# A vision tower on eight cores: weight splits placed by tables, dense blocks in pairs, both norms' roots applied in the copies

## The chip, the cores and the metric

One Trainium2 chip, eight of its cores, one program on all of them. Each core computes one image of the batch, so the cores share the memory but exchange nothing. The metric is the device time of the slowest core in microseconds.

## The reference, cut to what matters

```python
h = tok_ref(x)                                  # 64 patches of 16 x 16 x 3, 192 wide, + b + position, class row
h = concat([cls_tok, h], axis=1)                # 66 rows
h = h + attn_ref(layernorm(h))
h = h + ffn_ref(layernorm(h))

# attn_ref: 12 heads of 16, complex queries and keys
sr = (qr @ kr.T + qi @ ki.T) * scale
si = (qi @ kr.T - qr @ ki.T) * scale
ctx = softmax(sqrt(sr * sr + si * si)) @ v

# ffn_ref: L = 4 layers, F = 768, 12 heads of 64, relative bias
for i in range(L):
    nx = t5_layer_norm(h, ln1[i])               # w * x * rsqrt(mean(x * x) + eps)
    attn = softmax(heads(nx @ q[i]) @ heads(nx @ k[i]).T + bias)
    h = h + (attn @ heads(nx @ v[i])) @ o[i]
    nx = t5_layer_norm(h, ln2[i])
    y = relu(nx @ wi[i]) @ wo[i]                # the dense block
    if i in (1, 3):                             # 8 experts, each row uses its best two
        y = y + sum(cw[:, e] * (gelu(nx @ w1[e]) @ w2[e]) for e in range(8))
    h = h + y
return t5_layer_norm(h, ln_f)
```

All of it is in float32.

## The kernel before, in words

Each engine has a program of its own, written out by hand, and waits on semaphores; an engine works strictly in the order of its program. The 66 rows lie on 66 partitions, the 192 columns are cut into 128 and a tail of 64.

**The front.** TensorE multiplies the patches (six matrix products) after warm-up products on zeros (`warmth`), VectorE adds base rows and takes mean and variance, GpSimd takes the root of the variance (`inverse_root`, a sum and a power of -0.5), VectorE makes the normalized rows, TensorE transposes them (`x_transposes`) and multiplies by the complex weights in wc_sb. ScalarE and VectorE copy q, k and swapped k out and transpose them through TensorE; the scores' squares, roots, maximum, exponentials and context follow. The sum with h is normalized the same way (second root) and is the input of the first layer.

**The weights.** 52 matrices of 128 x 1152 numbers (576 KB each) come from memory one after another, issued by the SP queue (L320) into eight raw slots; two of these are tokw and wc_sb, which first hold the patch weights and the complex weights. A transfer into a slot waits until the matrix that was there has been split (`low_done`). To multiply in float32 from rounded parts, each matrix is split: ScalarE copies it to a rounded high part (`high_parts`, the copy at L748), and VectorE or GpSimd subtracts that from the raw to get the low part (`low_parts`, L273). A high part waits until the matrix has landed and the products that read its split slot ten matrices earlier are done (`weight_read`). GpSimd subtracts for the odd numbers over 1, VectorE for the even. Where in an engine's order a copy or a subtraction stands is written as a limit: `high_parts(split_at, first - 1)` makes all parts up to that number.

**A layer.** Transposes of h_pad (tp<-ident,h_pad), then xT_hi and xT_lo; ScalarE squares h for its mean square, GpSimd takes the root; products for q and k of six heads (q_tok copied by VectorE at L1012, k_tok by ScalarE at L751), then the other six, transposes (qkT), scores, shift by the row maximum, Exp (L829), v, context (ctxT), o products, the sum into h_pad (L1031), transposes again, and the dense block: `half_rows_in` for one half of 768 and then the other, hid, its transposes in two parts, products with the high parts of hid and with the low ones (hidT_hi, hidT_lo, L919). In layers 1 and 3 eight experts follow, two matrices each, their results added by VectorE (L954). `rows_main` and `rows_rest` are the paired form, in which two column halves alternate; the attention and the experts use it, the dense blocks of layers 0 and 2 don't.

## Time and profile before

| | us |
|---|---|
| median of 3 runs | 211.3 (210.17 to 211.49) |
| profiled execution | 211.44 |
| its span, slowest core (core 3) | 209.8 |
| outside the span | 1.64 |
| spans of cores 0 to 7 | 200.4, 207.1, 201.5, 209.8, 205.6, 206.9, 204.8, 204.1 |

A span runs from a core's first instruction to its last. Times inside are counted from the start of the span of the core named. A row of the timeline merges instructions of one kind that follow each other; the duration is from the first one's start to the last one's end.

### The profile page before, as it was taken

The numbers are of one execution on the slowest core, as the hardware profiler recorded it, in microseconds if no ns is written. First come the engines' busy times: TensorE is split into PE (matmuls) and PEld (weight loads), VectorE is DVE, ScalarE is ACT, GpSimd is POOL, SyncE is SP. The second block draws the span as 40 slices with busy tenths as digits, with TensorE's granted clock in tenths as the row PEclk, the third lists the DMA queues.
The fourth block names the chain that finished last, engine by engine and source line by source line (L and its number), as shares of the span: only waits on it lengthen the run. The fifth ranks groups of instructions, "written<-read, shape, count | busy, mean of one in ns | idle before, by whom it ended". The sixth has DMA issues, their size and how long they took to land.

```text
span 209.8 us, 4679 instructions; the slowest of 8 cores (200.4 to 209.8 us)
## 1 busy us (share of the span) xinstructions
PE 189.4 (90%) x1500; PEld 123.6 (59%) x1500; DVE 122.2 (58%) x265; ACT 115.7 (55%) x191; POOL 96.4 (46%) x72
## 2 busy tenths in 40 slices
PE   6779978998899889999999888899889999999991
PEld 2322525475455656677788746564647656887890
DVE  0122676237664262689999852662724467999762
ACT  0052479746426554499866655824184649995300
POOL 5010303493104910159999984001088012999901
PEclk9975599699999987999999999959999999999997
DMA  5985999430482630248899992029309005670000
GB/s 116 273 282 94 283 312 338 148 116 0 157 313 96 196 145 0 61 178 261 276 319 321 340 397 116 0 58 383 105 21 322 19 12 214 191 262 3 0 3 13
DMA packets 9837, 35.38 MB, mean 169 GB/s; under 512 B 1957, under 2 KB 2195, under 8 KB 9813
## 3 DMA queue, kind: packets, MB, share of 16 engines
q1 hardware_dynamic: 9813, 35.07, 51.2%
q8 instruction: 13, 0.21, 0.4%
q14 instruction: 11, 0.09, 0.1%
HBM read 35.01 MB, written 0.06 MB: 167 GB/s over the span
## 4 chain that ended last, share of the span: by engine, by line
PE 58%; DMA 10%; issue 10%; ACT 8%; DVE 6%; POOL 4%; SPq 1%; POOLq 0%; DVEq 0%; ACTq 0%
PE big L394 40%; PE sc L394 11%; DMA raw<-weights 8%; PE tp L471 4%; ACT split L748 3%; POOL split L273 3%; DVE split L273 2%; DMA tokw<-weights 2%; ACT v_tok L751 1%; PE tp L476 1%; DVE hidT_lo L919 1%; POOL bias_split L369 1%; PE tp L394 1%; DVE shift L1016 1%; ACT k_tok L751 1%
## 5 line engine op out<-in xcount | busy, mean ns | idle before, releaser
L273 POOL TENSOR_TENSOR split<-raw,split 128x1152 fp32r<-128x1152 f32 x19 | 61.4, 3252 | 7.4 <-DVE cw L942 6.7
L748 ACT ACTIVATE split<-raw 128x1152 fp32r<-128x1152 f32 x40 | 44.9, 1160 | 4.3 <-DMA raw<-weights 4.1
L273 DVE TENSOR_TENSOR split<-raw,split 128x1152 fp32r<-128x1152 f32 x21 | 38.8, 1849 | 2.9 <-POOL rstd L341 1.0
L394 PE MATMUL big<-split,xT_hi 128*66 128x384 f32 (+1 forms) x192 | 36.5, 354 | 0.1
L340 POOL TENSOR_SCALAR rstd<-ms 66x1 f32<-66x1 f32 x9 | 1.9, 215 | 65.6 <-ACT sq L778 65.5
L394 PE MATMUL big<-split,hidT_hi 128*66 128x192 f32 x240 | 26.1, 257 | 0.3
L394 PEld LDWEIGHTS big<-split,hidT_hi 128*66 128x66 f32 x240 | 21.9, 137 | 5.3 <-issue 5.0
L394 PEld LDWEIGHTS big<-split,xT_hi 128*66 128x66 f32 (+1 forms) x192 | 16.3, 135 | 13.8 <-issue 11.7
L394 PE MATMUL big<-warm 128*128 128x512 bf16 x59 | 19.8, 460 | 4.2 <-POOL warm L343 1.7
L273 POOL TENSOR_TENSOR split<-wc_sb,split 128x1152 fp32r<-128x1152 f32 x6 | 20.5, 3411 | 6.6 <-DVE cw L942 6.6
L394 PE MATMUL big<-split,xT_lo 128*66 128x384 f32 (+1 forms) x96 | 21.8, 343 | 0.0
L394 PE MATMUL big<-split,hidT_lo 128*66 128x192 f32 x120 | 14.4, 253 | 1.0 <-DVE hidT_lo L919 1.0
L1012 DVE TENSOR_SCALAR q_tok<-big,rstd 66x384 f32<-66x384 f32 x8 | 4.9, 614 | 16.9 <-PE big L394 16.9
L751 ACT ACTIVATE xT_hi<-tp,feat_sb 128x66 fp32r<-128x66 f32 x8 | 2.5, 316 | 22.0 <-PE tp L464 17.5
L853 ACT ACTIVATE hid<-big,rstd 66x384 f32<-66x384 f32 x20 | 10.6, 574 | 5.4 <-PE big L394 5.4
L1057 DVE CAST hidT_hi<-tp 128x198 fp32r<-128x198 f32 x36 | 11.3, 353 | 3.3 <-PE tp L471 3.3
L919 DVE TENSOR_TENSOR hidT_lo<-tp,hidT_hi 128x198 fp32r<-128x198 f32 x40 | 12.6, 351 | 0.0
L394 PEld LDWEIGHTS big<-split,hidT_lo 128*66 128x66 f32 x120 | 11.6, 137 | 1.6 <-issue 1.6
L471 PE MATMUL tp<-ident,hid 66*128 66x66 f32 x120 | 11.6, 227 | 0.8 <-DVE hidT_lo L919 0.8
L394 PEld LDWEIGHTS big<-warm 128*128 128x128 bf16 x59 | 5.4, 111 | 11.6 <-issue 10.0
L394 PEld LDWEIGHTS big<-split,xT_lo 128*66 128x66 f32 (+1 forms) x96 | 9.5, 136 | 4.2 <-issue 2.0
L394 PE MATMUL sc<-split,xT_hi 128*66 128x384 f32 (+1 forms) x64 | 11.7, 352 | 0.0
(157 smaller groups left out, 294.6 us busy)
## 6 DMA issues: line engine op xcount, KB each, us to landing
raw<-weights SPq DMA_DIRECT2D x40, 576.0 KB, 6.2
tokw<-weights SPq DMA_DIRECT2D x6, 576.0 KB, 4.9
wc_sb<-weights SPq DMA_DIRECT2D x6, 576.0 KB, 6.0
o_raw<-weights SPq DMA_DIRECT2D x4, 576.0 KB, 8.3
wc_sb<-wcomplex SPq DMA_DIRECT2D x1, 768.0 KB, 7.4
tokw<-tok_w SPq DMA_DIRECT2D x2, 288.0 KB, 4.7
bias<-bias_rows SPq DMA_DIRECT2D x1, 204.2 KB
patch_sb<-patches SPq DMA_DIRECT2D x1, 198.0 KB, 2.8
```

Of the source, the lines that this page charges most:

```text
L273: engine.tensor_tensor(w[:, 1, :], raw[m % RAW_SLOTS][:, 0:SLOT], w[:, 0, :].bitcast(F32), ALU.subtract).then_inc(lo_ready[parity], 1)
L369: nc.gpsimd.tensor_tensor(bias_split[:, 1], bias[:, :], bias_split[:, 0].bitcast(F32), ALU.subtract).then_inc(bias_ready, 1)
L394: return nc.tensor.matmul(out_ap, lhsT, rhs, start=first, stop=last, **kw)
L471: last = nc.tensor.transpose(bank_ap[:, n * S:(n + 1) * S], src[:, j * 128:(j + 1) * 128], ident[0:S, 0:S])
L476: last = nc.tensor.transpose(tp[g][0:S, j * S:(j + 1) * S], prob[:, g, j, :], ident[0:S, 0:S])
L748: return nc.scalar.activation(dst, src, ACT.Copy)
L751: return nc.scalar.activation(dst, src, ACT.Identity, scale=scalar)
L853: nc.scalar.activation(hid[n % 2][:, b * HALF:(b + 1) * HALF], hid_banks(e)[b][0:S, 0:HALF], ACT.Gelu if e else ACT.Relu, scale=rstd[:, k: ...
L919: return nc.vector.tensor_tensor(dst, whole, hi.bitcast(F32), ALU.subtract)
L1012: nc.vector.tensor_scalar(tok["q"][:, half * HALF:(half + 1) * HALF], big[2 * half][0:S, 0:HALF], rstd[:, k:k + 1], None, ALU.mult).then_i ...
L1016: nc.vector.tensor_reduce(shift[:, half].rearrange("p (b j) -> p b j", b=2), scores(half)[0:S, :, 0:HP * S].rearrange("p b (j n) -> p b j ...
L1057: nc.vector.tensor_copy(hi[:, part_of[part], :], tiles(tp[part])).then_inc(hTd_ready, 1)
```

## The change

- **Tables.** `LOW_BY_POOL` says which low parts GpSimd makes (36 of 52, before 25). `POOL_LOWS`, `DVE_LOWS`, `HIGHS` and the `LAST_` pairs give for each layer the limits at each place. New places on ScalarE are after each half's qkT copy, after each exponential, and after ctxT; GpSimd waits for the second `diag_ready` of the layer (the inverse sums of its second half) before its second group. In the experts no high part is made in the turn before the last. In the front the high parts go up to number 6, not 7, before layer 0's transposes are read.
- **Dense blocks in pairs.** Layers 0 and 2 use `rows_in`; both transposes of hid stand first, then all high products, then all low ones; VectorE has no subtraction between them.
- **The roots of both norms.** The rows that are transposed are only centred. The first root is applied in the copies of q, k, swapped k and v. For the second, GpSimd works out the mean square from variance and root, and gives one factor for the copies after it; VectorE scales h.
- **The embedding.** The bias row is no longer a product on TensorE but a sum on VectorE ahead of time; the patch weights come in three parts; the relative bias' product stands first.
- **q and k side by side** in the complex projection: both main products, then both tails, v before the transposes, q's transposes first.
- **The maximum** is taken from the roots, so that it needs no root of its own. Function tables are loaded by a one-element activation (`table_of`): Sqrt at the start, Exp after the roots and at the start of layer 2.
- Counts of warm-up products change; the gate's products are put in another order.

```diff
+LOW_BY_POOL = {m for m in range(len(SPLITS)) if 3 <= m < 14 or 27 < m < 40 or m % 2 and m > 14}
+
+POOL_LOWS = ((6, 8, 10), (13, 14, 14), (32, 34, 36), (39, 40, 40))
+DVE_LOWS = (3, 15, 28, 41)
+HIGHS = ((8, 9, 10, 12, 13, 14), (15, 16, 17, 18, 18), (32, 33, 34, 36, 37, 38), (39, 40, 41, 43, 43))
+LAST_LOWS, LAST_HIGHS = (29, len(SPLITS)), (32, len(SPLITS))
...
 
         def low_by(m):
 
-            return m % 2 if m > 1 else 0
+            return int(m in LOW_BY_POOL)
...
             sp.dma_start(patch_sb[:, :, :], patches).then_inc(in_tok[0], 16)
-            for part in range(2):
-                ks = slice(part * PATCH_K // 2, (part + 1) * PATCH_K // 2)
+            for part in range(3):
+                ks = slice(part * PATCH_K // 3, (part + 1) * PATCH_K // 3)
                 sp.dma_start(tokw_sb[:, ks, :], tok_w[:, ks, :]).then_inc(in_tok[part], 16)
+                if part == 0:
+                    sp.dma_start(buckets_sb[:, :], buckets).then_inc(in_bias, 16)
...
-            sp.dma_start(buckets_sb[:, :], buckets).then_inc(in_bias, 16)
...
+            done(nc.gpsimd.tensor_scalar(ms[:, 1:2], mv[:, 1, 1:2], rstd_ln[:, 1:2], rstd_ln[:, 1:2], ALU.mult, ALU.mult))
+            done(inverse_root(rstd[:, 1:2], ms[:, 1:2], EPS_RMS))
+            nc.gpsimd.tensor_tensor(rstd[:, 1:2], rstd[:, 1:2], rstd_ln[:, 1:2], ALU.mult).then_inc(rstd_ready, 1)
...
+                    if k > 1:
+                        pool.wait_ge(ms_ready, k - 1)
+                        inverse_root(rstd[:, k:k + 1], ms[:, k:k + 1], EPS_RMS).then_inc(rstd_ready, 1)
...
+                        split_at = low_parts(nc.gpsimd, pool, 1, split_at, POOL_LOWS[layer][0])
+                        pool.wait_ge(diag_ready, 2 * (layer + 1))
+                        split_at = low_parts(nc.gpsimd, pool, 1, split_at, POOL_LOWS[layer][1])
+                    else:
+                        split_at = low_parts(nc.gpsimd, pool, 1, split_at, POOL_LOWS[layer][2])
+                if layer in MOE_LAYERS:
+                    i = MOE_LAYERS.index(layer)
+                    pool.wait_ge(cw_ready, i + 1)
+                    for e in range(blocks_of(layer)):
+                        split_at = low_parts(nc.gpsimd, pool, 1, split_at, min(ahead(layer, e), LAST_LOWS[i]))
...
-            warmth(11, big[0])
...
+            warmth(6, big[0])
+            pe.wait_ge(in_bias, 16)
+            mm(tp[1][0:H, 0:BIAS_COLS], rel_sb[:, :], oneh_sb[:, :], True, True).then_inc(bias_full, 1)
+            warmth(2, big[0])
...
+            last.then_inc(emb_full, 1)
+
+            warmth(6, big[0])
+            pe.wait_ge(consts_ready, 1)
             pe.wait_ge(bias_cols_ready, 1)
-            warmth(5, big[0])
             x_transposes(0, x0_pad)
+            warmth(2, big[0])
...
+            mm(big[1][0:S, 0:2 * D], x0T[:, 0, :], wc_sb[:, 2 * D:4 * D], True, False)
+            mm(big[0][0:S, 0:2 * D], x0T[:, 0, :], wc_sb[:, 0:2 * D], True, False)
             pe.wait_ge(xd_ready, 1)
-            mm(big[1][0:S, 0:2 * D], x0T[:, 0, :], wc_sb[:, 2 * D:4 * D], True, False)
...
+            pe.wait_ge(qa_ready, 1)
+            tiles_T(tp[0], tok["q"], range(CT)).then_inc(qT_full, 1)
...
-            warmth(4, big[3])
+            warmth(5, big[3])
...
-            pe.wait_ge(root_ready, 4)
+            pe.wait_ge(sub_ready, 1)
             warmth(2, big[3])
             pe.wait_ge(sub_ready, 2)
-            warmth(4, big[3])
+            warmth(1, big[3])
...
+                    warmth(4, big[0])
                     pe.wait_ge(cvar_ready, 2)
...
-                    pe.wait_ge(rstd_ready, 2)
-                    warmth(2, big[0])
+                    warmth(1, big[0])
...
-                    warmth(2, sc[0])
+                    pe.wait_ge(hid_d_ready, layer + 1)
+                    tiles_T(tp[1], hid[n % 2], seconds).then_inc(hT_full, 1)
                     parts = weight("w2", layer)
                     pe.wait_ge(hTa_ready, 2 * dense_before(layer) + 1)
                     rows_out_high(bank_ap, hi, parts, firsts)
-                    pe.wait_ge(hid_d_ready, layer + 1)
-                    tiles_T(tp[1], hid[n % 2], seconds).then_inc(hT_full, 1)
+                    pe.wait_ge(hTa_ready, 2 * dense_before(layer) + 2)
+                    rows_out_high(bank_ap, hi, parts, seconds)
...
-                    warmth(1, sc[0])
-                    pe.wait_ge(hTa_ready, 2 * dense_before(layer) + 2)
-                    rows_out_high(bank_ap, hi, parts, seconds)
...
-                    w1, banks = weight("w1", layer), hid_banks(0)
-                    half_rows_in(k, banks[0], w1, 0, hid_full)
-                    half_rows_in(k, banks[1], w1, 1, hid_full)
+                    rows_in(k, hid_banks(0), weight("w1", layer), hid_full)
...
+            def table_of(function):
+
+                nc.scalar.activation(table_bait[:, 1:2], table_bait[:, 0:1], function)
...
+            scaled(tok["q"][:, 0:2 * D], big[0][0:S, 0:2 * D], rstd_ln[:, 0:1]).then_inc(qa_ready, 1)
...
-
-                act.wait_ge(max_ready, g + 1)
-                nc.scalar.activation(mx[:, g], mx[:, g], ACT.Sqrt, scale=1.0 / DC).then_inc(root_ready, 1)
+            table_of(ACT.Exp)
...
-            split_at = high_parts(split_at, 8)
+            split_at = high_parts(split_at, 7)
...
+                if layer:
+                    mean_square(k)
+                if layer - 1 in MOE_LAYERS:
+                    table_of(ACT.Exp)
+                split_at = high_parts(split_at, HIGHS[layer][0])
...
+                    split_at = high_parts(split_at, HIGHS[layer][1])
...
+                    split_at = high_parts(split_at, HIGHS[layer][2])
...
-                split_at = high_parts(split_at, first)
+                split_at = high_parts(split_at, HIGHS[layer][3])
...
-                split_at = high_parts(split_at, first + 1)
+                split_at = high_parts(split_at, HIGHS[layer][4])
...
+                    if layer not in MOE_LAYERS:
+                        split_at = high_parts(split_at, HIGHS[layer][5])
+                    elif e != blocks_of(layer) - 2:
+                        split_at = high_parts(split_at, min(ahead(layer, e), LAST_HIGHS[MOE_LAYERS.index(layer)]))
...
-                    out, twice(src[:, cols]), mv[:, i, 0:1], rstd_ln[:, i:i + 1], ALU.subtract, ALU.mult))
+                    out, twice(src[:, cols]), mv[:, i, 0:1], None, ALU.subtract))
...
+            bias_columns()
+            dve.wait_ge(in_rows, 16)
+            done(nc.vector.tensor_tensor(base_sb[:, :], base_sb[:, :], tokb_sb[:, :], ALU.add))
...
+            nc.vector.tensor_scalar(tok["k"][:, 0:2 * D], big[1][0:S, 0:2 * D], rstd_ln[:, 0:1], None, ALU.mult).then_inc(kd_ready, 1)
...
-                dve.wait_ge(root_ready, 2 * (g + 1))
+                dve.wait_ge(root_ready, g + 1)
+                nc.vector.tensor_reduce(mx[:, g], prob[:, g], AX_X, ALU.max).then_inc(max_ready, 1)
+                dve.wait_ge(max_ready, g + 1)
                 nc.vector.tensor_tensor(prob[:, g], prob[:, g], bcast(mx[:, g], S), ALU.subtract).then_inc(sub_ready, 1)
...
+                if layer == 0:
+                    dve.wait_ge(rstd_ready, 2)
+                    done(nc.vector.tensor_scalar(h[:, :], h[:, :], rstd_ln[:, 1:2], None, ALU.mult))
                 dve.wait_ge(rstd_ready, k + 2)
-                split_at = low_parts(nc.vector, dve, 0, split_at, first - 7)
...
-                split_at = low_parts(nc.vector, dve, 0, split_at, first - 3)
...
-                    split_at = low_parts(nc.vector, dve, 0, split_at, first - 1)
+                split_at = low_parts(nc.vector, dve, 0, split_at, DVE_LOWS[layer])
...
-                        split_at = low_parts(nc.vector, dve, 0, split_at, first - 1)
...
-                        if part == 0 and layer not in MOE_LAYERS:
-                            split_at = low_parts(nc.vector, dve, 0, split_at, first + 1)
+                    if layer not in MOE_LAYERS:
+                        add_block(layer, e)
...
-                        split_at = low_parts(nc.vector, dve, 0, split_at, ahead(layer, min(e, blocks_of(layer) - 2)))
...
+                    if layer in MOE_LAYERS and e < blocks_of(layer) - 2:
+                        split_at = low_parts(nc.vector, dve, 0, split_at, ahead(layer, e))
```

## Rows read from the trace of the kernel before

**Rows 1.** The page: the chain by engine, and the granted clock in 40 slices.
```profile
PE 58%; DMA 10%; issue 10%; ACT 8%; DVE 6%; POOL 4%; SPq 1%; POOLq 0%; DVEq 0%; ACTq 0%
...
PEclk9975599699999987999999999959999999999997
```

**Rows 2.** The view of cores: span and mean granted clock.
```profile
core 3: 209.8 us, clock 0.929
```

**Rows 3.** Core 3 by windows: window, length, busy of five engines, clock, DMA.
```profile
12.70:26.30 13.60, 12.94 (x49) 4.91 (x50) 4.89 (x7) 6.24 (x10) 1.89 (x1) 0.50 0.75 203
```

**Rows 4.** Timeline of core 3, front: start, duration, engine, line, operation, idle before.
```profile
25.00 0.93 PE L394 MATMUL sc<-kT,qkT 32*66 32x132 f32 x6
...
33.79 3.26 ACT L748 ACTIVATE split<-raw 128x1152 fp32r<-128x1152 f32 x3
...
36.95 1.15 ACT L748 ACTIVATE split<-tokw 128x1152 fp32r<-128x1152 f32 x1
...
38.07 0.60 DVE L912 TENSOR_SCALAR h_pad<-h,mv,rstd_ln 66x128 f32<-66x128 f32 x2 [1.19 <-POOL rstd_ln L341]
...
39.37 0.32 ACT L751 ACTIVATE xT_hi<-tp,feat_sb 128x66 fp32r<-128x66 f32 x1 [0.21 <-PE tp L464]
```

**Rows 5.** Timeline of core 0, the same two steps.
```profile
20.07 0.56 PE L394 MATMUL sc<-kT,qkT 32*66 32x132 f32 x6
...
33.77 0.32 ACT L751 ACTIVATE xT_hi<-tp,feat_sb 128x66 fp32r<-128x66 f32 x1 [0.17 <-PE tp L464]
```

**Rows 6.** Core 3's transfer of m = 6: its issue, and us to landing.
```profile
19.59 0.73 SPq L320 DMA_DIRECT2D tokw<-weights  x1
...
tokw<-weights SPq DMA_DIRECT2D x1, 576.0 KB, 12.6
```

**Rows 7.** Timeline of core 3, end of layer 0's attention and its dense block.
```profile
51.88 2.17 PE L394 MATMUL big<-o_raw,ctxT 128*66 128x192 f32 x12
...
53.70 1.35 DVE L273 TENSOR_TENSOR split<-tokw,split 128x1152 fp32r<-128x1152 f32 x1
...
55.39 0.25 PE L464 MATMUL tp<-ident,h_pad 66*128 66x66 f32 x1 [0.70 <-DVE h_pad L1031]
...
58.78 0.70 PE L394 MATMUL big<-split,xT_lo 128*66 128x384 f32 x2
...
61.66 1.34 DVE L273 TENSOR_TENSOR split<-raw,split 128x1152 fp32r<-128x1152 f32 x1
...
64.54 0.22 PE L464 MATMUL tp<-ident,h_pad 66*128 66x66 f32 x1
```

**Rows 8.** Timeline of core 3, layer 1's first q and k.
```profile
65.42 3.26 ACT L748 ACTIVATE split<-raw 128x1152 fp32r<-128x1152 f32 x3
...
67.33 0.62 DVE L1012 TENSOR_SCALAR q_tok<-big,rstd 66x384 f32<-66x384 f32 x1 [1.57 <-PE big L394]
...
68.58 0.56 ACT L751 ACTIVATE k_tok<-big,rstd 66x384 f32<-66x384 f32 x1
...
69.29 0.37 PE L471 MATMUL tp<-ident,k_tok 66*128 66x66 f32 x3 [0.82 <-ACT k_tok L751]
```

**Rows 9.** Timeline of core 3, layer 2's first exponential.
```profile
131.10 1.28 ACT L829 ACT_TABLE_LOAD   x1 [0.36 <-PE sc L394]
...
132.40 0.50 ACT L829 ACTIVATE prob<-sc 66x396 f32<-66x396 f32 x1
```

**Rows 10.** Timeline of core 3, end of layer 1's experts.
```profile
114.47 1.17 ACT L748 ACTIVATE split<-raw 128x1152 fp32r<-128x1152 f32 x1 [1.95 <-DMA raw<-weights]
...
116.53 0.56 PE L471 MATMUL tp<-ident,hid 66*128 66x66 f32 x6 [0.76 <-DVE hidT_lo L919]
...
119.03 2.52 DVE L273 TENSOR_TENSOR split<-raw,split 128x1152 fp32r<-128x1152 f32 x1 [0.53 <-ACT split L748]
...
122.55 0.25 PE L464 MATMUL tp<-ident,h_pad 66*128 66x66 f32 x1 [0.76 <-DVE h_pad L954]
```

**Rows 11.** Timeline of core 3, two subtractions on GpSimd in layer 0.
```profile
41.08 5.27 POOL L273 TENSOR_TENSOR split<-raw,split 128x1152 fp32r<-128x1152 f32 x2
```

## Prediction of the time

> **What bounds the kernel now.** I read the chain that ended last, then the cores, then the slowest core's timeline from stage to stage. In the chain TensorE holds 58%, and 10% each go to transfers and to issue [rows 1]: no engine is full from end to end, and what an edit is worth depends on the stage. Each stage starts when the two transposes of the normalized rows run (tp from h_pad), so I measure from one such transpose to the next. On core 3, the slowest [rows 2], TensorE ran from 12.70 to 26.30 us at a granted clock of 0.50, the 1.2 GHz level [rows 3]; core 0 ran that part at full clock and reaches its first scores at 20.07 against 25.00, and its first xT_hi at 33.77 against 39.37 [rows 4, 5]. The profiled run took 211.44 us, 1.64 more than its longest span; the median is 211.3, so the profile is a fair stand-in. I add 1.6 to the span that I arrive at.
>
> **A. The front.** Roots of both norms go into the copies, the product of the second root is taken on GpSimd from var times the squared root, the score roots need no second root of a maximum, the Exp table is loaded early. On the path before, the rows wait 1.19 us for GpSimd's root ahead of the second pair of transposes [rows 4]; the first norm has a like wait. These go. With both shortened chains the transposes alone could come near 30.5 on core 3: scores some 6 us earlier (no wait for the root, q's transposes first, three stretches of warm-up shorter), then 0.75 less in the chain of exponentials and 1.1 in the norm. But what is next late is not on that chain. ScalarE works in order, and ahead of x_main(1) the program has it copy weights up to m = 6 (it was 7). The fifth of these transfers after the pause, into tokw, is issued at 19.59 and lands 12.6 us later, at 32.2 [rows 6]. I see nothing that brings it forward: the SP queue passes the bias rows' round trip only when the weights queued ahead of it have landed. The copy of m = 6 takes 1.15 [rows 4], so xT_hi starts at 33.4 rather than 39.37: **-6.0**. Bounds: -3 (the landing late and the clock low, below) and -9 (no landing in the way, 30.5). Before, three copies from 33.79 and one at 36.95 [rows 4] stood behind the landings without hurting, as x_main came at 39.37; that cover is gone, which is why I stop at 6.0.
>
> **B. Layer 0 after attention.** The o products end at 54.05, but the sum into h_pad waits behind a subtraction that VectorE began at 53.70 and ended at 55.05; the transposes wait 0.70 for it [rows 7]. The tables move that subtraction to GpSimd: **-0.9**, between -0.7 (that wait) and -1.0 (55.05 less 54.05).
>
> **C. Dense blocks in pairs**, layers 0 and 2. From the transposes at 55.39 to the last first-matrix product at 59.48 are 4.09 us [rows 7]. The paired form is already there for q and k of layer 1: from 64.54 [rows 7] to the q copy at 67.33 [rows 8] are 2.79. That saves 1.3. Then from 59.48 to the next transposes at 64.54 are 5.06, in which VectorE works a split of 1.34 that began at 61.66 ahead of the second low part [rows 7]; without it the low part is ready when its copy is. What this is worth lies between 0 (other products fill) and 1.34; I take 0.6, as the last low products before had only that to wait for and ran behind the high ones by about so much. **-1.9 per layer, -3.8 together**, bounds -2.6 and -5.3. The whole hidden row is now complete before its transposes, and VectorE's half of hid follows ScalarE's by nothing, so no new wait is added there.
>
> **D. The copy of k behind splits.** In layer 1 q_tok starts at 67.33, but ScalarE is in three weight copies from 65.42 to 68.68 and starts k_tok at 68.58; TensorE waits 0.82 for it [rows 8]. The tables leave fewer copies there and put the others inside the attention (after each qkT copy, after exp, after ctxT). I take -1.0 for layers 1, 2 and 3 each, between 0.82 and the 1.25 by which q_tok is ahead: **-3.0**. What the moved copies cost: the one after the first qkT copy holds up k_tok's second half by 1.15 less the 0.6 that ScalarE was idle there, and TensorE by about 0.35; so **+1.4** in four layers (0 if the second half has slack, 2.2 if the whole 0.55 shows).
>
> **E. The Exp table.** In layer 2 the load of 1.28 stands between the shifted scores and the first exponential; it starts at 131.10, and the exponential follows at 132.40 [rows 9]. It moves to the layer's start. TensorE has other products meanwhile, so I take a third: **-0.45**, bounds 0 and -1.28. The Trainium skill, "ScalarE: Activation LUTs", section "What ACT_TABLE_LOAD costs", states about 1283 ns for the load and 1380 ns more of drain, 2.66 us in all; the trace agrees with the first and shows the exponential 0.02 after the load, no drain. By the page's sum the load at the start of layer 2 would end after k's copy is due and layer 2 would be 1.0 longer, the total 198 instead of 197.
>
> **F. End of layer 1's experts.** ScalarE waits 1.95 for a landing and then copies weights at 114.47, ahead of the last hidden rows; TensorE idles 0.76 at 116.53. VectorE begins a split of 2.52 at 119.03, ahead of the last two sums, and the transposes at 122.55 wait 0.76 [rows 10]. The tables leave no copy of a weight in front of the last hidden rows, and drop the last VectorE split: **-1.5** (0.76 twice), bounds 0 and -2.5. The eight experts of layers 1 and 3 are bound by TensorE's own products and stay; so does the tail.
>
> **G. Edits taken at nothing.** GpSimd takes 36 of 52 subtractions where it had 25. Two of its subtractions took 5.27 [rows 11] against VectorE's 1.35 [rows 7]. It waits for the second diag_ready of a layer before the next two, and queued behind them is the second norm's root (VectorE's and ScalarE's copies wait for that): 5.3 after diag_ready is about where the mean square is ready, so I see between 0 and 1 us per layer, and take nothing. The copies of q, k and v gain an operand; a copy of that form and width takes 0.56 in all [rows 8], so the operand adds less than that, and the landing of A covers it. Tails side by side, the embedding's bias moved off TensorE, the gate's order: none to half a microsecond, hidden by the landing of A.
>
> **Sum.** -6.0 -0.9 -3.8 -3.0 +1.4 -0.45 -1.5 = -14.25; 209.8 - 14.25 = 195.55, and with 1.6 outside: **197 us**. Core 1 by the same terms comes near 194, so core 3's kind stays the last.
>
> **Rivals.**
> R1, nothing holds the front: the weights land earlier than I read, as SP's queue gets free sooner, or fewer half-clock stretches. Then A is -9, and the time 194 or less. For it: the bias columns are ready earlier. Against: 12.6 us of landing is queue, not issue. Chance 0.15.
> R2, the clock: warm-up products are cut at the start (11 to 6), and TensorE has little to do while ScalarE waits for m = 6. The whole front is then at the lower level, as on core 3 already, and the first products of layer 0 with it. With scores 3 us earlier than 25.00, the same 14.4 after them and 1.85 less there, xT_hi comes at 34.5 in place of 33.4, and I allow up to 3 more for layer 0's first products; if the scores come no earlier at all, xT_hi is at 37.5: 198 to 203. For it: TensorE ran at half clock in that stretch on core 3 [rows 3]; the row of granted clock shows another dip, at the start of layer 0, slice 8 [rows 1], after the idle end of the front. The Trainium skill, "TensorE: Matmul & The Clock Gate", section "What's actually happening", says that the throttled state is the default and activity releases it; by that rule this rival would hold on more cores than before, and the rows agree as far as the dip goes. Chance 0.18.
> R3, the moved copies merely delay other steps on ScalarE, which has the same 52 copies to do: D is nil, and the time is 200. For it: the engine is the same. Against: three copies in one go are what the row shows [rows 8]. Chance 0.08.
> R4, slower: ScalarE is in order, and at the twelve new places inside the four attentions a copy can block on a transfer, since GpSimd's slower subtractions free raw slots later. One such wait is in the trace, 1.95 us [rows 10]. It decides from the point at which the twelve average 1.2 us each, which takes back the 14.25; at 1.5 each it gives 197 + 18 = 215. Against: that wait is the longest of its kind that I found, and it lies among the experts, each of which uses up two weights, not in an attention. Chance 0.02.
> R5, the change does not do what it says: VectorE's freed time is not on any path, C falls to its lower bound, A is held by the clock. 209 to 212. Chance 0.02.
>
> **How the numbers follow.** Forecast 0.55 (195 to 199), R1 0.15, R2 0.18, R3 0.08, R4 and R5 0.02 each. A measurement of this kernel can tell about 1%, 2.1 us, from no change. Faster by over 1%: all but R4 and R5, 0.96; within 1%: 0.02; slower: 0.02. The range for 8 in 10 reaches down to 191 (R1 with C and F at their better ends) and up to 203 (R2's end).
>
> **What would show it.** A: xT_hi of layer 0 just after the copy of m = 6, at 33 to 34 on core 3; if it starts well before the landing, R1. C: 7.2 from dense transposes to the next layer's, from 9.15. D: k_tok within 0.2 of q_tok. E: no table load after layer 2's first scores. F: no split before the last sums of layer 1. R2: a granted clock of 0.50 into layer 0's first products on most cores. R4: ScalarE waits for transfers between qk and ctxT. I am wrong if SP's queue moves the landings, if GpSimd's subtractions are late for the products that read them, or if TensorE's clock falls in the new gap.

## The result, and the profile after

The changed kernel takes 193.39 us (median of 4 runs, 192.80 to 195.73) where the kernel before takes 211.27 (210.17 to 211.49): ratio 0.915, 95% interval 0.905 to 0.926. The profiled execution took 192.8, its slowest core 191.1, so 1.7 lie outside the span, as before. Forecast were 197, with 191 to 203. In the first, second and eleventh experiment the profiled execution was itself a long one, so of those three traces the sizes of steps are taken from cores at full clock or from what all eight cores show alike.

The page of core 6, now the slowest: the chain by engine, and the granted clock in 40 slices.

```profile
PE 70%; DMA 12%; SPq 4%; issue 4%; POOL 3%; DVE 3%; ACT 2%; POOLq 0%; ACTq 0%; DVEq 0%
...
PEclk9999696579999999999999999999999999999999
```

TensorE's part of the chain rose from 58% to 70% [rows 1], and behind the ninth slice the clock doesn't fall any more. Two cores in the view of cores (span, mean clock), against [rows 2]:

```profile
core 3: 188.9 us, clock 0.982
...
core 6: 191.1 us, clock 0.963
```

Stage by stage, from one pair of transposes of h_pad to the next (the first from the start to xT_hi), the slowest core of each:

| stage | before, core 3 | after, core 6 | difference | forecast |
|---|---|---|---|---|
| start to first xT_hi | 39.37 | 33.84 | -5.5 | -6.0 (A) |
| to the end of layer 0's attention | 16.02 | 17.56 | +1.5 | -0.55 (B, D's price) |
| layer 0, dense | 9.15 | 7.21 | -1.9 | -1.9 (C) |
| layer 1, attention | 18.08 | 15.60 | -2.5 | -0.65 (D) |
| layer 1, dense and experts | 39.93 | 37.48 | -2.45 | -1.5 (F) |
| layer 2, attention | 19.94 | 15.57 | -4.4 | -1.1 (D, E) |
| layer 2, dense | 9.13 | 6.97 | -2.2 | -1.9 (C) |
| layer 3, attention | 16.59 | 15.87 | -0.7 | -0.65 (D) |
| layer 3, rest | 41.62 | 41.00 | -0.6 | 0 |
| sum | 209.83 | 191.10 | -18.7 | -14.25 |

The table sets core 3 before against core 6 after, and core 3 had lost the clock from 12.70 to 26.30 [rows 3]; after, no core's clock falls ahead of 18.0. Until the end of its work core 0's clock fell once in the kernel before (31.2 to 34.6) and once in the changed one (18.0 to 24.9). Its span fell from 200.4 to 187.2, by 13.2, of which 1.8 lie ahead of xT_hi (33.77 to 31.99).

The front on core 6, in the columns of [rows 4]:

```profile
18.92 0.56 PE L410 MATMUL sc<-kT,qkT 32*66 32x132 f32 x6 [0.23 <-ACT kT L747]
...
31.37 0.32 PE L466 MATMUL tp<-ident,h_pad 66*128 66x66 f32 x1
...
32.77 1.16 ACT L744 ACTIVATE split<-tokw 128x1152 fp32r<-128x1152 f32 x1 [1.12 <-DMA tokw<-weights]
...
33.84 0.30 ACT L747 ACTIVATE xT_hi<-tp,feat_sb 128x66 fp32r<-128x66 f32 x1
...
34.28 1.52 PE L410 MATMUL big<-split,xT_hi 128*66 128x384 f32 x4 [1.63 <-ACT xT_hi L747]
```

ScalarE waits 1.12 for the landing of number 6, copies it, and makes xT_hi at its end, 2.5 after the transposes: the end of term A, step by step. On all eight cores xT_hi starts as that copy ends, 0.4 to 3.1 after the transposes. TensorE stands idle for 1.63 until xT_hi is there, and its window (columns as in [rows 3]) shows the clock around that:

```profile
30.05:40.29 10.24, 8.61 (x32) 4.55 (x30) 3.42 (x8) 4.75 (x7) 9.05 (x9) 0.50 1.00 329
```

Layer 0's first products, from 34.28 on, run at the 1.2 GHz level until 40.29. That is the +1.5 in the table's second row. On core 6 the clock had fallen at 30.05, ahead of that idle time; on core 5, where TensorE was idle for 2.85 at the same place, it fell at 34.45, within the idle time. Cores 0 and 4, at full clock from 25 on, take 15.8 and 15.9 from transposes to transposes there, where core 6 takes 20.0.

Layer 2's start and the end of layer 1 on core 6, against [rows 9] and [rows 10]:

```profile
108.15 0.40 DVE L959 SCALAR_TENSOR_TENSOR h_pad<-big,cw,h_pad 66x192 f32<-66x192 f32 x1
...
111.69 0.22 PE L466 MATMUL tp<-ident,h_pad 66*128 66x66 f32 x1
...
112.68 1.28 ACT L770 ACT_TABLE_LOAD   x1
...
113.97 0.20 ACT L770 ACTIVATE table_bait<-table_bait 1x1 f32<-1x1 f32 x1
...
114.48 0.61 DVE L1022 TENSOR_SCALAR q_tok<-big,rstd 66x384 f32<-66x384 f32 x1 [1.57 <-PE big L410]
114.50 0.58 ACT L747 ACTIVATE k_tok<-big,rstd 66x384 f32<-66x384 f32 x1 [0.32 <-PE big L410]
```

No subtraction stands ahead of the last sums, the table is loaded while TensorE works on q and k, and k_tok starts with q_tok.

### The profile page after: what moved, and what is told of

The parts are those of the page before. It is cut to its first block, busy times and chain, and to the rows that moved or that the text cites. A ratio compares the mean times of both kernels' runs of the same rounds, so it can differ in the third digit from the quotient of the medians.

```text
span 191.1 us, 4662 instructions; the slowest of 8 cores (187.0 to 191.1 us)
## 1 busy us (share of the span) xinstructions
PE 174.9 (91%) x1489; PEld 119.7 (63%) x1489; DVE 108.6 (57%) x256; ACT 116.3 (61%) x190; POOL 121.5 (64%) x84
## 4 chain that ended last, share of the span: by engine, by line
PE 70%; DMA 12%; SPq 4%; issue 4%; POOL 3%; DVE 3%; ACT 2%; POOLq 0%; ACTq 0%; DVEq 0%
PE big L410 49%; PE sc L410 13%; PE tp L473 7%; DMA tokw<-weights 6%; DMA bias_rows<-bias_cols 5%; POOL split L281 2%; SPq L329 2%; DVE shift L1026 1%; ACT v_tok L747 1%; SPq L307 1%; DVE rc L928 1%; PE tp L478 1%; PE tp L468 1%; DVE inv_diag L1030 0%; PE tp L410 0%
## 5 line engine op out<-in xcount | busy, mean ns | idle before, releaser
L281 POOL TENSOR_TENSOR split<-raw,split 128x1152 fp32r<-128x1152 f32 x27 | 81.2, 3029 | 10.2 <-DVE cw L947 6.1
L744 ACT ACTIVATE split<-raw 128x1152 fp32r<-128x1152 f32 x40 | 45.4, 1161 | 4.2 <-DMA raw<-weights 4.2
L281 DVE TENSOR_TENSOR split<-raw,split 128x1152 fp32r<-128x1152 f32 x13 | 26.3, 2027 | 2.2 <-POOL rstd L350 1.0
L410 PE MATMUL big<-split,hidT_hi 128*66 128x192 f32 x240 | 25.5, 255 | 0.8 <-ACT hidT_hi L744 0.8
L281 POOL TENSOR_TENSOR split<-wc_sb,split 128x1152 fp32r<-128x1152 f32 x6 | 18.2, 3032 | 8.1 <-DVE cw L947 6.0
L410 PE MATMUL big<-warm 128*128 128x512 bf16 x56 | 19.1, 470 | 1.9 <-POOL warm L352 1.7
L410 PE MATMUL big<-split,hidT_lo 128*66 128x192 f32 x120 | 13.9, 252 | 0.0
L924 DVE TENSOR_TENSOR hidT_lo<-tp,hidT_hi 128x198 fp32r<-128x198 f32 x40 | 12.5, 353 | 2.0 <-ACT hidT_hi L744 2.0
L1022 DVE TENSOR_SCALAR q_tok<-big,rstd 66x384 f32<-66x384 f32 x8 | 4.9, 613 | 14.6 <-PE big L410 14.6
L281 POOL TENSOR_TENSOR split<-tokw,split 128x1152 fp32r<-128x1152 f32 x3 | 7.9, 2643 | 6.9 <-DVE inv_diag L1030 6.9
L473 PEld LDWEIGHTS tp<-ident,hid 66*128 66x128 f32 x120 | 9.6, 142 | 2.8 <-issue 2.6
```

The lines of the kernel that those rows point to most:

```text
L281: engine.tensor_tensor(w[:, 1, :], raw[m % RAW_SLOTS][:, 0:SLOT], w[:, 0, :].bitcast(F32), ALU.subtract).then_inc(lo_ready[parity], 1)
L410: return nc.tensor.matmul(out_ap, lhsT, rhs, start=first, stop=last, **kw)
L473: last = nc.tensor.transpose(bank_ap[:, n * S:(n + 1) * S], src[:, j * 128:(j + 1) * 128], ident[0:S, 0:S])
L744: return nc.scalar.activation(dst, src, ACT.Copy)
L924: return nc.vector.tensor_tensor(dst, whole, hi.bitcast(F32), ALU.subtract)
L1022: nc.vector.tensor_scalar(tok["q"][:, half * HALF:(half + 1) * HALF], big[2 * half][0:S, 0:HALF], rstd[:, k:k + 1], None, ALU.mult).then_i ...
```

## The experiments

All are edits of the changed kernel; all times in us, median and range, ratio to the kernel before with its interval.

**1. Fewer copies ahead of layer 0.**

```diff
-            split_at = high_parts(split_at, 7)
+            split_at = high_parts(split_at, 5)
```

> Edit: in the front ScalarE copies high parts only up to number 4 before layer 0's transposes are read (limit 5 in place of 7); numbers 5 and 6 move behind xT_hi, to the start of layer 0. Theory (term A of the prediction: the copy of number 6, held by its landing, sets xT_hi of layer 0): xT_hi on ScalarE no longer starts at the end of the copy of number 6 (32.8 to 34.5 in the changed kernel) but within 0.5 us of the transposes (31.4 to 33.2), 0.8 to 2.7 earlier by core; the three copies now ahead of k_tok still wait for landings up to 34 to 35, so k_tok may lose some of it; span 189.5 to 191 in place of 191.1, time near 192. Rival (the landing is not what holds layer 0, its clock or its products are): xT_hi moves, but the transposes at the end of layer 0's attention do not, 193.4 as before; or slower by up to 1 us as k_tok waits for number 7.

193.02 (190.97 to 196.33), 0.919 [0.890, 0.948]: no gain that can be told. On all eight cores xT_hi now follows the transposes by 0.32 to 0.41, as term A has it; on core 6:

```profile
31.60 0.22 PE L466 MATMUL tp<-ident,h_pad 66*128 66x66 f32 x1
...
31.92 0.32 ACT L747 ACTIVATE xT_hi<-tp,feat_sb 128x66 fp32r<-128x66 f32 x1 [2.89 <-PE tp L468]
...
35.30 0.56 ACT L747 ACTIVATE k_tok<-big,rstd 66x384 f32<-66x384 f32 x1
```

So the copy that waits for the landing did set xT_hi. But the copies now stand between xT_hi and k_tok, and on core 0 TensorE waited 1.64 for k_tok, behind the copy of number 7: the same wait, one step on.

```profile
35.66 0.37 PE L473 MATMUL tp<-ident,k_tok 66*128 66x66 f32 x3 [1.64 <-ACT k_tok L747]
```

On cores 0 and 5, with waits of 1.64 and 2.64 there, the clock was at 0.50 for the next 17 us; they are the slowest. Cores 2 and 6, which waited 0.48, ended at 187.7.

**2. Copies back at the start of the layers.**

```diff
-HIGHS = ((8, 9, 10, 12, 13, 14), (15, 16, 17, 18, 18), (32, 33, 34, 36, 37, 38), (39, 40, 41, 43, 43))
+HIGHS = ((9, 9, 9, 10, 11, 12), (15, 15, 15, 16, 17), (35, 35, 35, 36, 37, 38), (41, 41, 41, 43, 43))
```

> Edit: the high parts go back from the places inside the attention to the start of each layer (three copies ahead of k_tok in layers 1 to 3), all else as in the changed kernel. Theory 1 (term D): k_tok starts 1.2 us after q_tok in layers 1, 2 and 3, TensorE idles 0.8 there, the attention of each is 0.65 longer than 15.6 and 15.9: span +2.0, time 195.4. Theory 2 (D and the clock: the idle time at k_tok is what let the clock fall inside layers 1 and 2 before): besides that, a stretch of granted clock 0.50 comes back in the attention of layer 1 or 2 on several cores, costing 1 to 3 us on those: 196 to 198. Rival (the place of the copies is indifferent, ScalarE has the same work): 193.4.

208.31 (203.79 to 209.96), 0.980 [0.967, 0.994]: most of the gain is gone. On core 2, at full clock from layer 0's products on, layer 1's attention takes 16.39 and layer 3's 16.69, against 15.6 and 15.9: +0.8 each, all cores alike, with the wait of [rows 8] back to the hundredth:

```profile
59.88 0.56 ACT L747 ACTIVATE k_tok<-big,rstd 66x384 f32<-66x384 f32 x1
...
60.59 0.37 PE L473 MATMUL tp<-ident,k_tok 66*128 66x66 f32 x3 [0.82 <-ACT k_tok L747]
```

Layer 2, where the table load now stands ahead of three copies, takes 17.9 on the cores at full clock, +2.3. TensorE waits 2.32 for k_tok there. Five cores show a stretch at 0.50 in it and take 22.9 to 24.3; layer 0, whose copies moved too, has such stretches on five cores as well. In the fastest of the ten executions the slowest core took 202.1, 10 more than core 2 here, so the lower clock isn't that of one execution. So D's size holds (0.8 net, 0.65 forecast), the copies' place is not indifferent, and the clock comes on top.

**3. No early load of the Exp table.**

```diff
-                if layer - 1 in MOE_LAYERS:
-                    table_of(ACT.Exp)
```

> Edit: the early load of the Exp table at the start of layer 2 is left out, so that the load comes at the first exponential again. Prediction's term E: layer 2's attention is 0.45 longer than its 15.6. Second reading (from core 0, where layer 2 fell by 2.0 against 0.8 and 0.7 in layers 1 and 3): the whole load shows, 1.2 longer, 16.8; time 194.6. With a drop of the clock in layer 2 on some cores, up to 3 more. Rival (the load is covered either way): 193.4.

196.23 (194.79 to 196.94), 0.937 [0.920, 0.954]: 2.8 over the changed kernel. Cores 0 and 4 take 16.4 for layer 2's attention, +0.8 on 15.6. The six others take 18.0 to 19.4, each with a stretch at half clock there; core 5's window:

```profile
122.40:129.20 6.80, 6.80 (x41) 4.63 (x38) 1.35 (x5) 3.13 (x5) 5.20 (x2) 0.50 0.42 130
```

Layer 2 of the kernel before had such stretches on five of its cores (1, 2, 3, 5 and 7), core 3's 6.8 long, in the same place; the changed kernel's trace has none there. So the load's 1.28 costs 0.8 by itself and 1.6 to 3 through the clock. How the two hang together is not shown: in the 8 us ahead of each of the six falls TensorE's longest wait was 0.35. Nor does the early load always keep the clock: of the 88 core profiles in the eleven traces with it and with the copies of layers 1 to 3 spread, four have such a stretch in layer 2 (two in experiment 1, one each in 7 and 12). One thing I can't explain: layer 3's attention is 0.27 shorter here.

**4. The gate's products in the old order.**

```diff
-                        mm(tp[1][0:S, 0:EXPERTS], x[0:TAIL, 1, :], gate_split[0:TAIL, part, i, 1, :], n == 0, False)
-                    for n, (x, part) in enumerate(products):
-                        last = mm(tp[1][0:S, 0:EXPERTS], x[:, 0, :], gate_split[:, part, i, 0, :], False, n == 2)
+                        mm(tp[1][0:S, 0:EXPERTS], x[:, 0, :], gate_split[:, part, i, 0, :], n == 0, False)
+                        last = mm(tp[1][0:S, 0:EXPERTS], x[0:TAIL, 1, :], gate_split[0:TAIL, part, i, 1, :], False, n == 2)
```

> Edit: the gate's six products in the old order (128 rows and 64 rows in turn) instead of the three of 64 rows and then the three of 128. The prediction took this edit at nothing. Theory from the two traces (the first products of expert 1 start 3.54 us after the transposes before and 2.97 after): each change between heights costs, so layers 1 and 3 are 0.57 longer each, 37.5 becomes 38.05 and the last 41.0 becomes 41.5; time 194.5. Rival (the 0.57 came from elsewhere, as from ScalarE's copies at that place): no change, 193.4.

195.95 (194.83 to 197.15), 0.936 [0.914, 0.957]. Layer 1's second half takes 38.02 to 38.11 on all cores against 37.5, layer 3's 41.53 to 41.61 against 40.9 to 41.0: +0.6 each, as expected. Old order, core 3, from transposes at 72.54:

```profile
75.18 0.67 PE L410 MATMUL tp<-gate_split,xT_hi 128*66 128x8 f32 x4
75.78 0.37 PE L410 MATMUL tp<-gate_split,xT_lo 128*66 128x8 f32 x2
76.08 0.91 PE L410 MATMUL sc<-split,xT_hi 128*66 128x384 f32 x4
```

New order in the changed kernel, core 6, from transposes at 74.21:

```profile
76.76 0.22 PE L410 MATMUL tp<-gate_split,xT_hi 64*66 64x8 f32 x2
76.84 0.20 PE L410 MATMUL tp<-gate_split,xT_lo 64*66 64x8 f32 x1
76.97 0.28 PE L410 MATMUL tp<-gate_split,xT_hi 128*66 128x8 f32 x2
...
77.17 0.89 PE L410 MATMUL sc<-split,xT_hi 128*66 128x384 f32 x4
```

Six products of 8 columns take 0.90 in turn and 0.41 sorted by height, which is the number of rows multiplied over (from the first one's start to the next products). The Trainium skill, "TensorEngine Tiling (Array Packing)", section "Key Properties", says that a change of tiling mode drains the engine; the trace agrees that a change costs: with five changes in place of one the six products take 0.49 more, some 0.12 for each of the four.

**5. Copies spread over layer 0.** Experiment 1, and

```diff
-HIGHS = ((8, 9, 10, 12, 13, 14), ...
+HIGHS = ((6, 7, 8, 10, 12, 14), ...
```

> Edit: as the first experiment (high parts up to number 4 ahead of layer 0), and in layer 0 the copies that follow are spread: number 5 after xT_hi, 6 and 7 after the two halves' qkT copies and exponentials, then two, two and two. Theory (what held layer 0 in the first experiment was the copy of number 7, held by its landing ahead of k_tok, with TensorE idle 1.6 us and the clock at 0.50 from 36.6 to 53.6 on two cores): k_tok starts with q_tok, the attention of layer 0 is 15.5 to 16.5 on cores at full clock, xT_hi at 30.4 to 32.5; slowest core 187 to 189.5, time 189 to 191. Rival (the clock falls there for want of products, whatever k_tok does): stretches at 0.50 between 35 and 55 on two or three cores again, 193 to 195.

192.75 (189.99 to 193.65), 0.930 [0.924, 0.936]; spans of 186.5 to 188.3 in the profiled execution, where the changed kernel has 187.0 to 191.1. k_tok starts with q_tok on every core. Layer 0's attention, from transposes to transposes, takes 15.66 to 16.60, and no core shows a stretch at 0.50 behind 34. The front's own stretch (27 to 34 on five cores) stays.

**6. Four more warm-up products.** Experiment 5, and one more after the second `sub_ready`, one after the transposed exponentials, two ahead of `bias_ready`.

> Edit: the run before this one, and four more warm-up products between the front's exponentials and its bias products (1 more, 1 more, 2 more). Theory (the stretch at 0.50 at 27 to 35 us on most cores comes from the front's small products, 1.6 us of them with 16 columns each, and from the waits around them): the stretch is gone or shorter on most cores, each saving 0.3 to 1.5 in layer 0; 188 to 190. Rival (warm-up products only add themselves to TensorE's order): the transposes 0.4 to 0.9 later, same stretches: 0.5 longer than the run before this one.

190.37 (189.41 to 191.54), 0.919 [0.911, 0.927]; the fastest of all that I ran. In the profiled execution no core falls to 0.50 after 25.4 until the end of its work; layer 0's attention is 15.74 to 15.79 on every core, the transposes are no later (30.1 to 31.9). Against the changed kernel (193.39, and 193.59 when run again) the medians differ by 3 and the ranges don't touch. But the ratios, each to the kernel before run beside it, are 0.919 against 0.915 and 0.924, so that a gain over the changed kernel is not shown by them. What is left in layer 0 is its dense block, 7.6; core 4:

```profile
47.28 2.66 POOL L281 TENSOR_TENSOR split<-wc_sb,split 128x1152 fp32r<-128x1152 f32 x1
...
48.46 0.19 ACT L778 ACTIVATION_READ_ACCUMULATOR sq<-h_pad 66x1 f32 x1
...
50.02 0.22 POOL L349 TENSOR_SCALAR rstd<-ms 66x1 f32<-66x1 f32 x1
...
51.10 0.58 ACT L858 ACTIVATE hid<-big,rstd 66x384 f32<-66x384 f32 x1 [0.34 <-POOL rstd L350]
```

The mean square is there at 48.65; GpSimd comes to the root 1.4 later, behind its second subtraction.

**7. Dense blocks as before**: `half_rows_in` and the old order of the transposes, with all tables as in the changed kernel.

```diff
-                    rows_in(k, hid_banks(0), weight("w1", layer), hid_full)
+                    half_rows_in(k, banks[0], w1, 0, hid_full)
+                    half_rows_in(k, banks[1], w1, 1, hid_full)
```

> Edit: the dense blocks of layers 0 and 2 as before (one half of 768 after the other, the second transposes between the products), the tables and all else as in the changed kernel; VectorE still makes no split there. Theory (term C: 1.3 of the 1.9 per layer is the paired form, 0.6 VectorE's split): layers 0 and 2 take 8.5 in place of 7.2 and 6.9, time 196. Rival 1 (most of C was the split on VectorE): 7.5 to 7.8, 194.5. Rival 2 (the order of the transposes costs too): 9.1 as before, 197.5.

197.42 (195.69 to 208.62), 0.947 [0.937, 0.957]. Both dense blocks take 8.50 to 8.57 on every core, against 7.2 and 6.95 of the changed kernel and 9.15 of the one before. So the pairs, with the order of the transposes, are worth 1.3 to 1.6, and 0.6 is left for VectorE's subtraction: both parts as forecast. The rows tell the pairs from the order: in layer 2 on core 6 of the changed kernel the last product with the first matrix ends 2.71 after the transposes, where it ended 4.09 after them before [rows 7].

**8. The second norm's root back in the rows.**

```diff
-                dve.wait_ge(cvar_ready, i + 1)
+                dve.wait_ge(cvar_ready, i + 1)
+                if i:
+                    dve.wait_ge(rstd_ready, 2)
```

and with it the product with the root in `centred(1)`, GpSimd's last product and the scaling of h left out.

> Edit: the second norm's root goes back into the rows ahead of their transposes (VectorE waits for GpSimd's root again); GpSimd's factor is then the mean-square root alone, and h is not scaled again. Theory (term A: on most cores the copy of number 6 sets xT_hi, so the norm's chain is covered): the transposes come 0.8 to 1.2 later, 32.2 to 34.4, xT_hi stays at 32.8 to 34.5 where the landing held it and moves by under 0.8 elsewhere: 193.4 to 194. Rival (the chain is on the path): xT_hi and the end 1.1 later on all cores, 194.5.

193.57 (192.70 to 194.26), 0.931 [0.924, 0.938]: the same as the changed kernel. From the first scores to the transposes the mean over cores is 13.3, against 13.1; xT_hi lies at 31.9 to 33.8. The chain is only 0.2 longer, not the 0.8 to 1.2 expected, and taking the root out of it bought nothing here. Layer 0's dense block took 6.9: with one product less on GpSimd, hid waits for TensorE there and no longer for the root.

**9. The changed kernel again.**

> The changed kernel itself, unaltered, beside the two that follow. 193 to 194; spans of 187 to 191.5 by core, the difference between cores again in layer 0 and where a stretch at 0.50 lies.

193.59 (193.42 to 193.67), 0.924 [0.909, 0.940]. The kernel before, run beside it, took 208.2 in the median of seven (207.68 to 212.15), so the fall is 14.6 here, where the result has 17.9.

**10. The end of layer 1's experts as before.**

```diff
-                    elif e != blocks_of(layer) - 2:
+                    else:
...
-                    if layer in MOE_LAYERS and e < blocks_of(layer) - 2:
+                    if layer in MOE_LAYERS and e != blocks_of(layer) - 2:
```

with number 28 given to VectorE, and its limit held at the last turn but one.

> Edit: at the end of the experts a weight copy stands on ScalarE again ahead of the last hidden rows, and VectorE makes number 28's low part ahead of the last sums (GpSimd before). Theory (term F: 0.76 for the copy and 0.76 for the split): layer 1 takes 39.0 in place of 37.5, time 195. Second reading (the two traces give 1.9 for the end of layer 1 once the gate's 0.57 is taken out): 39.4. Rival (the fall in layer 1 came from elsewhere, or the weight has landed by now and nothing waits): 37.5 to 37.8, 193.5.

193.90 (192.86 to 195.71), 0.929 [0.909, 0.948]. Layer 1 takes 37.47 to 37.52: the rival. Core 3, whose transposes opened this half at 72.11:

```profile
102.10 1.17 ACT L744 ACTIVATE split<-raw 128x1152 fp32r<-128x1152 f32 x1 [2.83 <-DMA raw<-weights]
...
106.62 1.36 DVE L281 TENSOR_TENSOR split<-raw,split 128x1152 fp32r<-128x1152 f32 x1 [0.17 <-DVE h_pad L959]
...
109.58 0.22 PE L466 MATMUL tp<-ident,h_pad 66*128 66x66 f32 x1
```

Copy and subtraction are back at their places, but the landing lets the copy start 29.99 after the transposes, and before it was 114.47 - 82.62 = 31.85 [rows 10], and the subtraction is done before the sums want VectorE. So the gain doesn't come from the places. What differs is the landing: the transfer of that matrix is issued 22.5 after the transposes in place of 23.9. That the earlier landing is the cause is argued from these rows; no run brings the late one back.

**11. One subtraction less ahead of GpSimd's root.**

```diff
-POOL_LOWS = ((6, 8, 10), ...
+POOL_LOWS = ((6, 7, 9), ...
```

on top of experiment 6.

> Edit: the run with spread copies and four more warm-ups, and on GpSimd in layer 0 one subtraction instead of two between the second diag_ready and the second norm's root (limits 6, 7, 9). Theory (in that run GpSimd reaches the root 1.4 us after the mean square is ready, as two subtractions of 2.6 stand ahead of it, and hid waits): layer 0's dense block 6.9 in place of 7.6, all else the same; spans 185.3 to 187.1, 0.6 less on every core; 189.7. Rival (the subtractions put off come back in layer 1: its root or its v products wait): dense 6.9 but layer 1's attention 15.6 plus 0.3 to 0.7, no gain.

194.28 (192.65 to 196.05), 0.925 [0.902, 0.948]: 4 more than experiment 6. Layer 0's dense block fell to 7.12, but layer 1's attention rose from 15.6 to 19.3 to 20.5, on all eight cores. Core 3:

```profile
56.45 10.45 POOL L281 TENSOR_TENSOR split<-raw,split 128x1152 fp32r<-128x1152 f32 x4
...
64.15 3.18 DVE L1030 TENSOR_TENSOR inv_diag<-ident,rc 66x396 f32<-66x396 f32 x1
...
67.47 0.93 PE L410 MATMUL sc<-inv_diag,ones 66*64 66x198 f32 x4 [1.29 <-DVE inv_diag L1030]
```

With four subtractions in a row GpSimd works into VectorE's inv_diag, which takes 3.18 where it takes 0.57 to 0.61 in the layers in which no subtraction stands beside it; TensorE waits 1.3 for it on every core, and on every core its clock then falls to 0.50 (on core 3 from 66.9 to 73.7). The subtraction put off came back at a worse place.

**12. Experiment 6 with the root in the rows.**

> Edit: the run with spread copies and four more warm-up products, and the second norm's root back in the rows as in the eighth run. Theory (with the landing out of the way the norm's chain is on the path now, while GpSimd's longer chain for the combined factor made layer 0's hid late): transposes and xT_hi 0.5 to 1.1 later, layer 0's dense block 6.9 in place of 7.6; sum between -0.2 and +0.4: 190 to 191. Rival (GpSimd's lateness has another source): dense stays 7.6 and the end is 0.5 to 1.1 later, 191.5.

190.78 (189.97 to 192.45), 0.924 [0.907, 0.941]. Scores to transposes 13.1 in place of 12.5, dense block 7.12 in place of 7.6: the two cancel, as expected. With the landing out of the way the norm's chain counts.

## Why the prediction was right, and where it was not

The time lies inside the range and the direction was forecast; the fall was 17.9, 14.3 forecast. Part of the difference is how much the kernel before loses by its clock from run to run: its medians beside the experiments lie between 208.2 and 210.9, experiment 9 has a fall of 14.6, and core 0's span fell by 13.2. By steps:

**A held in what sets xT_hi; its size owes much to luck.** -5.5 measured on the slowest cores, -6.0 forecast, and experiment 1 shows that the copy of number 6 sets xT_hi. But "scores some 6 us earlier" was put down to the shorter chain, and the rows say otherwise. Core 3's scores start at 25.00 before [rows 4] and core 6's at 18.92 after; on the four cores whose front kept the clock before (0, 2, 6 and 7) they start at 19.6 to 20.2, and after at 18.6 to 19.4 on all eight. So where the clock is kept the scores come about 1.2 earlier, and some 5 are the front's clock, which fell between 11 and 13 on the four other cores of the kernel before, and ahead of 18.0 on none of the changed one. The sum had no term for that, and R2 expected the contrary. Which edit keeps the clock up in the front stays open: no run takes one back. The shorter chain of the second norm is a gain in reserve: experiments 5 and 6 draw on it, and with the landing out of the way 0.6 of it shows (experiment 12).

**B held where the clock did.** From xT_hi to the transposes core 3 takes 15.44 in experiment 6 against 16.02 before: -0.58, forecast -0.55. In the changed kernel itself cores 0 and 4, at full clock there, take 15.34 and 15.41.

**C and D held**, by experiments 7 and 2.

**E was mis-sized by its cover.** "TensorE has other products meanwhile, so I take a third": 0.45. Alone it is 0.8, and with the load at its old place the clock fell behind it on most cores. The forecast priced the waits of layers 1 and 2 (D, E) by their length alone and had no term for the granted clock inside the layers. On core 3 that was in plain view: stretches at 0.50 at 77.5 and at 135.6, and layers 1 and 2 there took 1.7 and 2.3 more than on core 0. These 4.0 are the greater part of the 5.1 by which the table's rows for layers 1 and 2 (-2.5 and -4.4) pass the forecast (-0.65 and -1.1), the largest miss in the sum. That the early load mostly keeps the clock up in layer 2 is shown by experiment 3; for layer 1's stretch, which only two cores had, I have no run by itself. By the 2.66 that the Trainium skill, "ScalarE: Activation LUTs", section "What ACT_TABLE_LOAD costs", gives for a load with its drain, layer 2 was estimated 1.0 longer. The trace shows no such drain and decides: the load at 112.68 is followed at 113.97 by the next activation, and k_tok waited for TensorE, not for it.

**F had about the right size for the wrong reason.** 1.5 forecast; 2.45 less the gate's 0.6, 1.9, measured. The places of copy and subtraction, put back in experiment 10, cost nothing. The row pointed there: the copy of [rows 10] waited on a landing, and that landing comes 1.9 earlier in the layer now (what makes it earlier, beyond the gate's 0.6, no run shows).

**G missed the gate.** "the gate's order: none to half a microsecond, hidden by the landing of A": it lies on TensorE's path in two layers, far from that landing, 0.6 each, 1.2 in all. GpSimd's late root was taken at nothing, between 0 and 1; it cost 0.3 in layer 0 (7.21 against 6.92 in experiment 8), where ScalarE stood idle for 1.03 until the root was there:

```profile
54.49 0.58 ACT L858 ACTIVATE hid<-big,rstd 66x384 f32<-66x384 f32 x1 [1.03 <-POOL rstd L350]
```

**R2 came true in part.** Layer 0's first products ran at 0.50 on cores 5 and 6. From xT_hi to the transposes these two took 16.7 and 17.6, cores 0 and 4 took 15.3 and 15.4, so it cost 1.3 and 2.2 and made them the slowest cores. Ahead of 18.0 the clock held in the front, so forecast and rival mixed: -18.7 is -14.25, less 5.1 in layers 1 and 2, 0.95 for the end of layer 1 with its gate, 0.6 for layer 3's gate, some 0.3 in C, plus 2.1 in layer 0 and 0.5 in A.

## What to carry to other kernels

Where a profile has stretches at the lower clock on some cores, compare the same stage on a core without: the difference is a term of its own. A change that removes short waits can take it away, as in layer 2 here, so a sum that prices the waits by their length alone can be too small; and when the sum is taken from a core that lost the clock, part of what the change gains is that core's clock. In an in-order engine, follow a blocking copy to the place to which it is moved: it waits there for the same landing, and what stands behind it there pays. A wait that ends on a landing goes only when the instruction is moved to where the landing is past (experiment 5) or when the transfer comes earlier; look at what issues it.

## What the runs showed of the hardware

An operation on VectorE with two operands in on-chip memory took 0.57 alone and 3.18 to 3.20 on all eight cores beside GpSimd's subtractions (experiment 11). On core 3 it began at 64.15; one subtraction ran from 61.69 to 64.32 and the next from 64.28 to 66.90, neither longer than usual, and it ended at 67.33. The Trainium skill, "SBUF — State Buffer", section "SBUF: two separate sides", says that the two engines share a port pair that the one that starts first holds for its whole instruction. The trace agrees that VectorE waits out a whole subtraction, as 3.18 is the 2.6 of one and 0.57; but the one that it waited out began, by its row, 0.13 after VectorE's, so who goes first is not told by the rows.

Six products of 8 columns each cost TensorE 0.5 less when those of one height stand together (experiment 4).

TensorE's clock fell from its level of 2.4 GHz to that of 1.2 on all eight cores behind one wait of 1.3 (experiment 11), and on six cores with no wait over 0.35 in the 8 us before (experiment 3).
